# Cross-attention on one core: a first batch with earlier splits and loads, and 21 maxima taken earlier in batches two to five

## The edit

Every tenth tile from 52 to 252 (21 tiles) takes one more maxima in its first gap. In the first batch, the second half of the keys is written twice by ScalarE (rounded and whole) and split by GpSimd piece by piece, and the second batch's inputs are loaded ahead of the first store of keys. Idle transposes stand behind four of the first items, and the warm-up writes another bank.

```diff
+AHEAD_AT = range(IN_BATCH, 5 * IN_BATCH, 10)
...
+WARM_BEHIND = {("pq", 0, HALVES - 1): 12, ("fk", 0, 0): 4, ("fk", 0, 1): 4, ("fk", 0, 2): 12}
...
-                more = s < CATCH_UP and k == 0
+                more = k == 0 and (s < CATCH_UP or s in AHEAD_AT)
                 self.gaps[s, k] = self.extras(s) if what == "extra" else self.take_maxima(what + more)
...
             store_first_q()
+            sp.wait_ge(first_lo, 3)
+            sp.wait_ge(rest_lo, KPIECES - 2)
+            load_x(1)
+            load_ctx(1)
             sp.wait_ge(first_k_low, KPIECES)
             store_first_k()
-            sp.wait_ge(first_lo, 1)
-            load_x(1)
...
             load_v(0, 1)
-            sp.wait_ge(first_lo, 3)
-            sp.wait_ge(rest_lo, KPIECES - 2)
-            load_ctx(1)
...
-            pool.wait_ge(act_took, took(plan.at["pk", 0, 1, KPIECES - 1]))
-            split_projection(0, KP, k_high[1], k_split[1])
+            for j in range(KPIECES):
+                cols = slice(KFIRST[j], KFIRST[j] + KWIDE[j])
+                pool.wait_ge(act_took, took(plan.at["pk", 0, 1, j]))
+                pool.tensor_tensor(whole[:, cols].bitcast(F32R), whole[:, cols], high_f32[:, cols], ALU.subtract
+                                   ).then_inc(second_k_low, 1)
+            pool.wait_ge(second_k_low, KPIECES)
             store_k(0, 1)
             split_ctx(1)
...
                 else:
                     m = it[2]
+                    if m and j == 0:
+                        act.wait_ge(first_k_written, 16 * KQ_STORES)
                     act.activation(high[:, cols], bank[:, 0:KWIDE[j]], ACT.Identity, bias=bk_col[:, m:m + 1]
...
-                if it[0] in ("fk", "gk") or it[:3] == ("pk", 0, 0):
+                if it[0] in ("fk", "gk", "pk"):
                     take_first(n)
...
-            for _ in range(WARM_UP):
-                pe.transpose(ring[RING - 1][:, 0:P], ident[:, :], ident[:, :])
+            def warm(count):
+                for _ in range(count):
+                    pe.transpose(s_bank[0][:, 0:P], ident[:, :], ident[:, :])
+
+            warm(WARM_UP)
             for n in plan.first:
                 item(n)
+                warm(WARM_BEHIND.get(plan.items[n], 0))
```

More of the change, by code:

```diff
@@ L328, in xattn_kernel @@
         first_k_low = sem("first_k_low")
+        second_k_low = sem("second_k_low")
         q_written = [sem(f"q_written{m}") for m in range(HALVES)]
@@ L666, in _ @@
                     pool.wait_ge(act_took, took(plan.at["pk", n, m, KPIECES - 1]))
-                    split_projection(b + m, KP, k_high[m], k_split[m])
+                    split_projection(b, KP, k_high[m], k_split[m])
                     store_k(n, m)
@@ L743, in take @@
                     _, b, m, j = it
-                    if j == 0 and b and m == 0:
+                    if j == 0 and m == 0:
                         for i in range(HALVES):
                             act.wait_ge(q_written[i], 16 * KQ_STORES * b)
-                    elif j == 0 and b:
+                    elif j == 0:
                         act.wait_ge(k_written[0], 16 * KQ_STORES * b)
-                    elif j == 0:
-                        act.wait_ge(first_k_written, 16 * KQ_STORES)
                     act.activation(whole[:, KFIRST[j]:KFIRST[j] + KWIDE[j]], bank[:, 0:KWIDE[j]], ACT.Identity,
```

## What the kernel has to compute

```python
q_ = (q @ Wq + bq).reshape(b, lq, N_HEAD, qh)
k_ = (k @ Wk + bk).reshape(b, lv, N_HEAD, qh)
v_ = (v @ Wv + bv).reshape(b, lv, N_HEAD, vh)
scores = jnp.einsum('bqhd,bkhd->bhqk', q_, k_) / np.sqrt(qh)
attn = jax.nn.softmax(scores, axis=-1)
out = jnp.einsum('bhqk,bkhd->bqhd', attn, v_).reshape(b, lq, V_DIM) @ Wo + bo
x = q + out
# then layer norm over the last axis, times ln_g, plus ln_b
```

## The kernel as it stood

| what | value |
|---|---|
| time, median of 3 (range) | 1294.67 us (1294.46 to 1296.0) |
| profiled execution: time, span | 1296.1 us, 1294.3 us |
| busy: PE / DVE / ACT / POOL | 97% / 84% / 76% / 33% |
| chain that ended last, by engine | PE 87%, DVE 5%, ACT 4% |
| waits of PE, the longest total | 5.9 us (one wait), 5.0 us (24 waits), 3.7 us (7 waits) |
| 0 to 40 us: PE busy, granted clock | 34.8 us, 0.87 |
| 75 to 150 us: PE busy, granted clock | 67.1 us, 0.93 |
| 312 to 474 us: PE / DVE busy, clock | 160.9 us / 140.7 us, 1.00 |
| 1250 to 1270 us: ACT busy, instructions | 20.0 us, 24 (one takes two heads) |

### One profiled run, no edit

The page is one execution under the profiler, slowest core; times in us unless marked ns, Lnnn a source line. Parts: engine busy times, 40 slices in busy tenths (PEclk is TensorE's granted clock), DMA queues, the critical chain, the costliest instruction groups (busy, mean ns, idle before and its releaser), DMA issues.

```text
span 1294.3 us, 22787 instructions
## 1 busy us (share of the span) xinstructions
PE 1257.8 (97%) x8604; PEld 599.4 (46%) x8604; DVE 1087.6 (84%) x1972; ACT 980.7 (76%) x1890; POOL 421.1 (33%) x349
## 2 busy tenths in 40 slices
PE   8997999999999999999999999999999999999987
PEld 6643444445544454444544445444544445444323
DVE  6796888998898978898789988889788988899942
ACT  4355778777787778777787777877788778877885
POOL 5662203633063420825017240453307241021301
PEclk8998999999999999999999999999999999999999
DMA  5666373923737255542828337372464516362100
GB/s 157 166 184 135 92 151 96 182 83 89 153 88 158 84 113 140 112 106 84 153 99 157 115 77 162 83 160 87 99 168 83 118 34 133 119 135 34 34 2 17
DMA packets 49333, 143.66 MB, mean 111 GB/s; under 512 B 13604, under 2 KB 16164, under 8 KB 49220
## 3 DMA queue, kind: packets, MB, share of 16 engines
q1 hardware_dynamic: 34248, 101.94, 35.1%
q0 software_dynamic: 14832, 40.27, 12.3%
q10 hardware_dynamic: 144, 0.00, 0.0%
HBM read 87.84 MB, written 53.35 MB: 109 GB/s over the span
## 4 chain that ended last, share of the span: by engine, by line
PE 87%; DVE 5%; ACT 4%; issue 2%; DMA 1%; POOL 1%; SPq 0%; POOLq 0%; DVEq 0%; ACTq 0%
PE psum L1192 29%; PE psum L1158 27%; PE psum L1064 9%; PE psum L1119 6%; PE psum L1096 6%; DVE mx L913 4%; PE psum L1139 2%; PE psum L1071 2%; PE psum L1085 2%; ACT probs L802 2%; ACT probs L811 2%; PE psum L1126 1%; DMA kparts<-whole 1%; DMA qrys<-qparts 1%; PE psum L1109 1%
## 5 line engine op out<-in xcount | busy, mean ns | idle before, releaser
L913 DVE TENSOR_REDUCE mx<-psum 128x1 f32<-128x512 f32 x1536 | 971.2, 684 | 132.3 <-PE psum L1064 131.9
L802 ACT ACTIVATE probs<-psum 128x512 f32<-128x512 f32 (+1 forms) x1592 | 838.1, 599 | 194.1 <-PE psum L1158 194.1
L1158 PE MATMUL psum<-qrys,keys 50*128 50x512 f32 (+1 forms) x1592 | 549.4, 437 | 5.9 <-ACT probs L802 5.0
L1064 PE MATMUL psum<-keys,qrys 48*128 48x512 f32 x1536 | 530.3, 440 | 10.1 <-DMA qrys<-qparts 5.9
L1158 PEld LDWEIGHTS psum<-qrys,keys 50*128 50x128 f32 (+1 forms) x1592 | 253.6, 182 | 413.9 <-ACT probs L802 377.3
L1192 PE MATMUL psum<-probs,vals 128*17 128x512 f32 (+1 forms) x3328 | 439.0, 599 | 3.5 <-ACT probs L811 1.0
L1064 PEld LDWEIGHTS psum<-keys,qrys 48*128 48x128 f32 x1536 | 242.9, 186 | 30.7 <-issue 9.5
L585 POOL TENSOR_TENSOR high<-whole,zero 128x1604 fp32r<-128x1604 f32 (+1 forms) x22 | 56.1, 2552 | 492.0 <-ACT whole L752 460.4
L1192 PEld LDWEIGHTS psum<-probs,vals 128*17 128x17 f32 (+1 forms) x3328 | 55.2, 95 | 135.9 <-issue 107.5
L614 POOL TENSOR_TENSOR rstd<-mv,eps 128x1 f32<-128x1 f32 x32 | 6.6, 205 | 287.7 <-DVE mv L964 215.4
L1096 PE MATMUL psum<-ctxT,wparts 128*128 128x402 f32 (+1 forms) x384 | 88.4, 366 | 4.0 <-DVE negT L946 3.7
(11 more groups left out here) (103 smaller groups left out, 624.6 us busy)
## 6 DMA issues: line engine op xcount, KB each, us to landing
keys<-kparts SPq DMA_DIRECT2D x62, 401.0 KB, 8.9
vunits<-v_stage SPq DMA_DIRECT2D x8, 1768.0 KB, 6.0
vals<-vunits SPq DMA_DIRECT2D x32, 442.0 KB, 4.9
keys<-kparts SPq DMA_DIRECT2D x62, 200.5 KB, 7.1
kparts<-high POOLq DMA_DIRECT2D x15, 802.0 KB, 8.2
kparts<-whole POOLq DMA_DIRECT2D x15, 802.0 KB, 10.1
ctx_in<-in_ctxT SPq DMA_DIRECT2D x7, 1604.0 KB, 6.8
qrys<-qparts SPq DMA_DIRECT2D x62, 128.0 KB, 9.0
```

Of the source, the lines that this page charges most:

```text
L802: act.activation(probs[0:rows, s % PBUFS, h * BANK:(h + 1) * BANK], s_bank[n % SBANKS][0:rows, :], ACT.Exp, scale=SCALE).then_inc(probs_re ...
L913: dve.tensor_reduce(mx[u % 2][:, i, p, t, c:c + 1], bank, AX.X, ALU.max).then_inc(dve_took, 1)
L1064: mm = pe.matmul(bank, qrys[g][rows, p, t * P:(t + 1) * P], keys[g][rows, p, c * BANK:(c + 1) * BANK], start=True, stop=True)
L1158: pe.matmul(s_bank[n % SBANKS][0:w, :], keys[g][rows, p, kt * P:kt * P + w], qrys[g][rows, p, :], start=True, stop=True).then_inc(scores_r ...
```

## Timing with the edit

New time over old: 1.0995, so slower.

The changed kernel takes 1425.07 us (median of 4, 1420.84 to 1436.18) against 1294.63 us of the kernel before: a ratio of 1.0995, 95% interval 1.0951 to 1.104. It is slower, by 130 us, and lies above the range of 1286 to 1346 us.

The account below looks back on a forecast made before the run. The prediction took TensorE to bound the kernel almost everywhere: 1294.7 + 51 (order of halves) - 7 (start) = 1338, the end's 4 us back offset by about 4 us, less some hidden by coupling: 1334 us, range 1286 to 1346 us.

Parts of the forecast that it names:

- against about 4 us for placing them earlier: Price of taking the 21 maxima before the end, about 4 us, set against 4 us back at the end.
- The order of halves: Odd order in pairs of tiles: 41 us where projections of keys or values run, 10 us in lighter pairs.
- The first batch: Store no longer waits for GpSimd, most of the 5.91 us wait for the third group goes: 7 us back.
- The end: Last tiles: 21 maxima make 5.25 tiles, falling from 2.45 us to the wide stage's 1.67 us: 4 us back.
- The rival that the order costs nothing: Other waits cover the order of halves, only the start's gain remains: 1287 us; chance of faster 0.24.

## Afterwards

### Why the prediction was wrong

It forecast slower, which held, at 1334 us and at most 1346; 1425.07 us were measured, against 1294.63 before. The main cause of the 130 us, and of the gap to the forecast, is a wait that the sum had no term for. Taking the maxima earlier makes them reach the next batch's keys and queries before these are loaded: TensorE stood for 43.7 us in six waits, and worked at half clock behind them (0.50 for 13 us after a wait of 10.65 us, at full work). The same kernel with the later batches' keys and values projected six tiles earlier, and with GpSimd splitting the first half of these keys ahead of its other work, had no such wait and took 1359.68 us, 65 us less, whatever else the moved projections do counted in. The second cause, which the prediction had, is the order of the halves: taking the maxima in pairs besides brought 1308.65 us, 51 us less again. The 14 us that are left over the kernel before are not explained; the 21 maxima taken earlier paid in no kernel that was run.

- **The step that failed is "against about 4 us for placing them earlier".** The prediction gave no rows for this price of the 21 maxima, and did not ask what they read. In the trace before, the queries of the next batch's first unit were issued at 475.99 us and, at some 9 us to landing, were there at about 485; that unit's first maxima came at 488.44, as these two lines of the timeline of the kernel before say (one of SyncE, one of TensorE).

```profile
475.99 1.09 SPq L413 DMA_DIRECT2D qrys<-qparts  x2
```

```profile
488.44 0.49 PE L1064 MATMUL psum<-keys,qrys 48*128 48x512 f32 x1
```

  So some 3 us were to spare, an estimate. A lead of 21 maxima, four to a tile of 2.94 us, is 15 us: some 12 us of wait once the lead is whole. Measured were 10.48 and 10.65 us in the batches that had all 21, and 4.93 us where nine had been taken.
- **The order of halves, forecast at 51 us.** Scores and maxima each use one half of the array's rows, 0 or 1 in turn, and one maxima more turns the maxima's halves over for all that follow. The prediction let 0, 0, 1, 1, 0, 0 take four steps for three, at 0.23 us a step (before, the second pair came 0.34 us behind the first, and the third 0.23 us behind the second). A stretch of six did take 1.13 us in place of 0.89; with the keys in time, the odd order against the even one cost 51 us; with one maxima more and otherwise the old lead, an odd order from the second batch on took 1390 us in place of 1294. But that the sum met the 51 us is luck, as two terms were off to opposite sides. Three stretches of 0.23 us were counted for a pair of tiles with a projection, and it was two, since the stretch behind a projection stayed at 0.67 us; and pairs without a projection of keys or values lost about as much (0.45 us, not 0.17).
- **How the steps come about was read wrongly as well.** It is not the neighbours in the program that count, but how many matmuls of a stretch each half has. Behind a projection the code has score, maxima, score, maxima on the halves 0, 0, 1, 1, which by neighbours makes three steps for two. In the trace both scores start at 445.62 us and both maxima at 445.95, two steps, as two of the four are on either half. In the stretch of six, four are on one half, and it takes four steps. On this the Trainium skill's page "TensorE: Matmul & The Clock Gate", section "The mechanism", has matmuls on different row groups overlapping, and all matmuls starting and ending in program order. The trace agrees with the overlap, but not with the order: the second score starts 0.33 us ahead of the maxima that stands before it in the code.
- **The first batch, forecast at 7 us back**: its wait of 5.91 us did go, and the tiles of the first batch took 155 us in place of 161.7; but in that execution they began 5.5 us later, at 82.0 us, behind 17 us at half clock from 62 us on. Alone the new first batch measured 1293.7 us, a ratio of 0.9977 with an interval that reaches 1.0001. The gain is there where the clock stays: three of its ten executions, at a granted clock of 0.997 to 0.999, took 1286.3 to 1288.0 us, and in the kernel with one maxima more, whose first batch is the same and which had the full clock there, the tiles began at 75.7 us and took 154.6. Why the clock falls at 62 us in some executions, and whether the added idle transposes or the shifted loads have a part in it, was not tried.
- **The end, forecast at 4 us back**: between tiles 388 and 398, by the starts of the multiplications by the values, the changed kernel made up 4.4 us on the kernel before. The size held; the terms did not, as the wide stage begins at tile 394 in place of 398, four tiles and not 5.25, and the tiles that it took over were dearer (the pair from 394 on went from 6.60 us to 3.67). A tile of the wide stage takes 1.83 us and not 1.67: the 24 instructions counted in 20 us were 23, one of them no exponential.
- **The rival that the order costs nothing, at 1287 us**, falls with the 51 us above.

What stays open: in two places, at 751 and 1284 us, the clock fell to half for 14 and 20 us with no wait of more than 1 us ahead of it, and cost some 17 us of the profiled execution, an estimate (half of these 34 us). Waits for VectorE of 0.24 to 0.34 us lie before the first of them, and nothing tells whether they are the reason.

### What to carry to other kernels

Before work is moved ahead, look up when its inputs land: the time to spare between the landing and the first reader bounds the lead, and here it was 3 us where 15 were taken. Where small matmuls share the array by halves, count the matmuls of each half in every stretch between matmuls that use all rows: here four to two took 1.13 us, three to three 0.89. An item moved alone turns the order over for all that follow; move them in pairs. And a wait of TensorE can cost more than its length: here 13 us of work behind one of 10.65 us ran at the half clock.

### What the runs showed of the hardware

The two halves of the array's rows each kept their own order, and one ran ahead of the other: behind a projection two scores, on halves 0 and 1, started together at 445.62 us and the two maxima at 445.95, though the code has a maxima between the scores.

The clock did not come back with the work: after the wait of 10.65 us TensorE was busy 13.00 of 13 us at 0.50, and only then had the full clock again. It also fell without a long wait: in the changed kernel TensorE was busy 10.28 of 11 us (740 to 751, clock 1.00), and from 751 to 765 it had 0.51.

```profile
740.00:751.00 11.00, 10.28 (x71) 5.36 (x67) 9.47 (x22) 7.31 (x15) 7.25 (x7) 1.00 1.04 188
751.00:765.00 14.00, 13.88 (x51) 5.37 (x51) 7.85 (x16) 5.66 (x12) 0.10 (x1) 0.51 0.58 155
```
